# Experts that fetch token rows by a slot list, in place of token rows scattered into expert slots

**Profile.** The page is one execution under the profiler, slowest core; times in us unless marked ns, Lnnn a source line. Parts: engine busy times, 40 slices in busy tenths (PEclk is TensorE's granted clock), DMA queues, the critical chain, the costliest instruction groups (busy, mean ns, idle before and its releaser), DMA issues. The chain is left out here.

```text
span 1486.9 us, 21045 instructions
## 1 busy us (share of the span) xinstructions
PE 1217.5 (82%) x7224; PEld 1071.3 (72%) x7224; DVE 833.1 (56%) x1718; ACT 552.3 (37%) x1011; POOL 532.2 (36%) x396
## 2 busy tenths in 40 slices
PE   5799999999999999926768787473169799999995
PEld 3677787888988888815657666363058699999995
DVE  2465566555355555546678988470135565555562
ACT  3444446543311212112444434230034355555552
POOL 1222223211200000056642331217710267777786
PEclk9778889999999999968888998586579899999998
DMA  7001100000139911031010000143323466666563
GB/s 242 30 22 36 43 29 31 27 15 25 33 56 165 168 43 43 26 126 35 29 44 15 14 28 15 58 137 119 119 67 99 112 150 152 154 158 157 148 134 43
DMA packets 107260, 116.99 MB, mean 79 GB/s; under 512 B 12574, under 2 KB 98046, under 8 KB 107058
## 3 DMA queue, kind: packets, MB, share of 16 engines
q1 hardware_dynamic: 63954, 70.94, 15.5%
q0 software_dynamic: 21552, 33.91, 10.4%
q10 hardware_dynamic: 21680, 11.16, 5.6%
HBM read 69.29 MB, written 46.55 MB: 78 GB/s over the span
## 5 line engine op out<-in xcount | busy, mean ns | idle before, releaser
L2273 POOL DMA_INDIRECT out<-expert_out,ew_idx x80 | 139.9, 1749 | 50.1 <-DVE expert_out L2374 26.0
L2282 POOL DMA_INDIRECT ew_gains<-batch_gates,ew_batch x80 | 87.7, 1096 | 120.5 <-DVE ew_weight L2351 96.8
L243 PE MATMUL X<-expert_hin,ew_h 128*128 128x320 f32 (+1 forms) x384 | 121.6, 317 | 10.4 <-ACT expert_silu L1855 7.9
L1314 POOL DMA_INDIRECT gathered<-ffn_out,slots x32 | 34.9, 1090 | 236.7 <-POOLq L251 225.3
L244 PE MATMUL X<-expert_hin,ew_h 128*128 128x320 f32 (+1 forms) x384 | 119.3, 311 | 0.0
L245 PE MATMUL X<-expert_hin,ew_l 128*128 128x320 f32 (+1 forms) x384 | 119.0, 310 | 0.0
L649 ACT ACTIVATE f_parts<-X 128x512 fp32r<-128x512 f32 x66 | 35.9, 595 | 178.2 <-PE X L1152 178.2
L1144 PE MATMUL Y<-rw,f_hS 128*128 (+1 forms) x396 | 100.5, 402 | 0.0
L798 DVE TENSOR_TENSOR f_parts<-f_hid,f_parts 128x512 fp32r<-128x512 f32 x64 | 51.9, 814 | 84.2 <-ACT f_parts L570 52.8
L1162 PE MATMUL X<-rw,f_parts 128*128 (+1 forms) x264 | 93.9, 393 | 1.5 <-DVE f_parts L907 1.5
L2024 POOL DMA_INDIRECT expert_rows<-x,slot x64 | 63.6, 994 | 56.0 <-DVE x L2134 36.3
(11 more groups left out here) (394 smaller groups left out, 3532.6 us busy)
## 6 DMA issues: line engine op xcount, KB each, us to landing
expert_rows<-a_mem ACTq DMA_DIRECT2D x1, 10320.0 KB, 85.7
ew_rows<-expert_rows SPq DMA_DIRECT2D x16, 645.0 KB
ew_raw<-in_L_ffn_w_gate SPq DMA_DIRECT2D x16, 352.0 KB
ew_raw<-in_L_ffn_w_up SPq DMA_DIRECT2D x16, 352.0 KB
a_xn<-ffn_rows SPq DMA_DIRECT2D x33, 128.0 KB, 2.4
ffn_out<-f_hid SPq DMA_DIRECT2D x33, 128.0 KB, 1.7
staging<-in_L_ffn_w SPq DMA_DIRECT2D x8, 512.0 KB, 3.7
x_residual<-c_x SPq DMA_DIRECT2D x8, 512.0 KB, 2.9
```

What stands on the lines that cost most here:

```text
L243: pe.matmul(out, wh, xh, start=start, stop=False)
L2273: pool.indirect_dma_start(dram["out"], bass.IndirectOffsetOnAxis(idx[:, un.q, j:j + 1], 0), sw.out[:, un.q, j, :], None, compute_op=ALU.ad ...
L2282: pool.indirect_dma_start(gains[:, un.q, j, :], None, dram["gates"], bass.IndirectOffsetOnAxis(batch[:, un.q, j:j + 1], 0), bounds_check=B ...
```

**Timings so far.**

| what | value |
|---|---|
| median of 3 runs | 1491.19 us (1486.78 to 1493.4) |
| the profiled execution's own time | 1488.68 us |
| its span | 1486.9 us |
| mean granted TensorE clock | 0.891 |
| PE, DVE, ACT, POOL busy | 1217.5, 833.1, 552.3, 532.2 us |
| POOL row scatters, 64 | 63.6 us busy |
| POOL gate gathers, 80 | 87.7 us busy |
| POOL adds into `out`, 80 | 139.9 us busy |

**Reference program.**

```python
def _L1_ffn_ref(x, router_w, router_b, w_gate, w_up, w_down, sw_gate, sw_up, sw_down):
    ...
    C = int(np.ceil(CAP_FACTOR * NK / E))          # 640
    x_tokens = x.reshape(N, d)
    probs = jax.nn.softmax(x_tokens @ router_w + router_b, axis=-1)
    vals, idx = jax.lax.top_k(probs, K)
    vals = vals / (jnp.sum(vals, axis=-1, keepdims=True) + 1e-09)
    idx_flat, vals_flat = idx.reshape(NK), vals.reshape(NK)
    oh_e = jax.nn.one_hot(idx_flat, E, dtype=x.dtype)
    pos = (jnp.cumsum(oh_e, axis=0) * oh_e).sum(axis=1) - 1
    within = (pos < C).astype(x.dtype)
    ...
    expert_inputs = jnp.zeros((E, C, d), x.dtype).at[idx_flat, pos_c].add(x_pair)
    expert_outputs = jax.vmap(_mlp)(expert_inputs, w_gate, w_up, w_down)
    gathered = expert_outputs[idx_flat, pos_c] * (vals_flat * within)[:, None]
    output_tokens = gathered.reshape(N, K, d).sum(axis=1)
    return x + _mlp(x, sw_gate, sw_up, sw_down) + output_tokens.reshape(b, s, d)
...
h = _layernorm(x, axis=-1) * (1 + cb) + sb
x = x + gb * _L1_ffn_ref(h, ...)
```

**Modification.** Every token row in DRAM becomes `[h | gate row | two weights | two expert numbers]`, 516 floats. `h` and the gate rows are written during the attention, the picks by one DMA in the shared stage. The place of each token-expert pair is split into a lane and a tile; one-hots of both, in bf16, are made on VectorE in 8 groups of 8 (units 1 to 4) and multiplied on TensorE, which gives, for each of the 16x640 slots, the number of its token. The experts then fetch rows and gate rows together with 80 indirect DMAs, up to two units ahead in four buffers. The residual stream stays in SBUF: GpSimd adds the gated rows to it in the shared stage. The scatters, the zero fill, the row loads, the gate gathers, the stores and loads of `x_residual` and the hardware loops of both stages are gone; the index arithmetic per unit is gone too.

```diff
-ROW = D + 2
+HROW = 2 * D + 4
+NBUF = 4
+NSLOT = SLOTS // P
...
-            "rows": nc.dram_tensor("expert_rows", [SLOTS, ROW], F32).ap(),
-            "xres": nc.dram_tensor("x_residual", [B * S, D], F32).ap(),
+            "tokens": nc.dram_tensor("token_rows", [B * S, HROW], F32).ap(),
...
-                if i == 4:
-                    act.wait_ge(endv, EV(0, "zero"))
-                    act.dma_start(dram["rows"].rearrange("(p q) (i r) -> p (q i) r", p=P, i=2),
-                                  zeros.unsqueeze(1).to_broadcast([P, 2 * SLOTS // P, ROW // 2])).then_inc(zero_out, 16)
...
# attention, SyncE
+            sp.wait_ge(wv, WV(0, "gb"))
+            for b in range(B):
+                sp.dma_start(dram["tokens"][b * S:(b + 1) * S, D:2 * D].rearrange("(c p) d -> p c d", p=P),
+                             k["gbrow"][:, b:b + 1].to_broadcast([P, NC, D])).then_inc(gates_out, 16)
             def store(c):
-                sp.wait_ge(fp, FP(c, "x"))
-                sp.dma_start(dram["xres"]...[:, :, c, :], xp[:]).then_inc(stored, 16)
+                sp.wait_ge(fv, FV(c, "h"))
+                sp.dma_start(dram["tokens"]...[:, :, c, 0:D], h[:]).then_inc(stored, 16)
# attention, GpSimd, ScalarE, VectorE
-                pool.tensor_tensor(xp[:], h[:], k["gbrow"][:], ALU.mult).then_inc(fp, 1)
-                pool.tensor_tensor(xp[:], xp[:], x[:, :, c, 0:D], ALU.add).then_inc(fp, 1)
-                act.copy(x[:, :, c, 0:D], h[:]).then_inc(fa, 1)
-                reach(v, fa, FA(c - 1, "keep"))
+                reach(v, stored, 16 * c)
...
# Swiglu.run
-        with self.eng.Fori(1, self.units // 2 - 1) as i:
-            turn(Unit(i, 0), True, True)
-            turn(Unit(i, 1), True, True)
+        for u in range(self.units):
+            turn(Unit(u), u + 1 < self.units, u > 0)
...
-def load_expert_rows(sp, dram, pre, un):
-    sp.dma_start(pre["rows"][:, un.q], dram["rows"][bass.ds(un.u * CAP, CAP)].rearrange("(j p) r -> p j r", p=P)).then_inc(pre["rows_in"][un.q], 16)
+def gather_expert_rows(pool, dram, pre, un):
+    for j in range(CAP // P):
+        n = un.u * (CAP // P) + j
+        pool.indirect_dma_start(pre["rows"][un.r][:, j, :], None, dram["tokens"], bass.IndirectOffsetOnAxis(pre["from"][:, n:n + 1], 0),
+                                bounds_check=B * S - 1, oob_is_err=False).then_inc(pre["rows_in"][un.r], 16)
...
# shared stage, GpSimd
-            for kk in range(NK):
-                ...
-                for tt in range(NT):
-                    pool.indirect_dma_start(dram["rows"], bass.IndirectOffsetOnAxis(slot[:, kk, tt:tt + 1], 0), tiles[:, tt, :], None,
-                                            bounds_check=SLOTS - 1, oob_is_err=False).then_inc(sent[kk], 16)
+            def keep_base(un):
+                pool.wait_ge(sw.pre_t, sw.PT(un.u, "turn1"))
+                pool.tensor_tensor(rows[:, un.q], rows[:, un.q], k["gbrow"][:, un.pair:un.pair + 1, :].to_broadcast([P, 4, D]), ALU.mult).then_inc(base, 1)
+                pool.wait_ge(base, BS(un.u, "gated"))
+                pool.tensor_tensor(half(un), half(un), rows[:, un.q], ALU.add).then_inc(base, 1)
+            for u in range(6):
+                keep_base(Unit(u))
+            pool.wait_ge(rt_v, RV(0, "from"))
+            pool.wait_ge(picks_out, 16)
+            gather_expert_rows(pool, dram, pre, Unit(0))
+            keep_base(Unit(6))
+            gather_expert_rows(pool, dram, pre, Unit(1))
+            keep_base(Unit(7))
# shared stage, VectorE, units 1 to 4, two groups each
+        def mark(v, g):
+            q = g % 2
+            ...
+            for i, (kk, tt) in enumerate(group(g)):
+                lo, hi = lof[:, kk, tt:tt + 1], hif[:, kk, tt:tt + 1]
+                v.tensor_scalar(at_lane[:, q, i], lane[:], lo, None, ALU.is_equal)
+                v.tensor_scalar(at_tile[:, q, i, 0], lane[:, 0:NSLOT], hi, pnf[:, 0:1], ALU.is_equal, ALU.mult)
+                ins = v.tensor_scalar(at_tile[:, q, i, 1], lane[:, 0:NSLOT], hi, tnf[:, tt:tt + 1], ALU.is_equal, ALU.mult)
+            did(ins)
# shared stage, TensorE
+            def place(g):
+                pe.wait_ge(rt_v, RV(0, f"grp{g}"))
+                for i in range(GRP):
+                    ins = pe.matmul(X[:, 1, 0:2 * NSLOT], at_lane[:, g % 2, i], at_tile[:, g % 2, i].rearrange("p a n -> p (a n)"),
+                                    start=g == 0 and i == 0, stop=g == NGRP - 1 and i == GRP - 1)
+                ins.then_inc(rt_t, 1)
# expert stage, GpSimd
             def turn(un, after, before):
+                if un.u + 2 < E1:
+                    gather(Unit(un.u + 2))
                 if before:
                     add(un.last())
-                if after:
-                    gather(un.next())
# expert stage, VectorE
-                v.tensor_tensor(sw.out[:, un.q], sw.out[:, un.q], gains[:, un.q], ALU.mult).then_inc(gated, 1)
+                v.tensor_tensor(sw.out[:, un.q], sw.out[:, un.q], rows[un.r][:, :, D:2 * D], ALU.mult).then_inc(gated, 1)
```

More of the change, by code:

```diff
@@ L1251, in layer1_attention @@
         FV = Steps(LN_VEC + "scale h logits top topi kept".split())
-        FP = Steps(LN_POOL + ["gate", "x"])
-        FA, FT_ = Steps("hT keep"), Steps("hT logits")
+        FP = Steps(LN_POOL)
+        FA, FT_ = Steps("hT"), Steps("hT logits")
         block = s.enter_context(nc.Block())
@@ L1306, in _ @@
             sp.wait_ge(stored, 16 * NC)
+            sp.wait_ge(gates_out, 16 * B)
         @block.gpsimd
@@ L1887, in mul, with expert_inputs @@
                         ALU.subtract).then_inc(self.main_v, 1)
-def expert_inputs(sb, sem, s):
+def expert_inputs(sb, sem, s, k):
+    near = sb("ew_rows", [P, 2, CAP // P, HROW], F32, s)
+    far = k["x"][:].rearrange("p b c d -> p (b c d)")[:, 0:2 * (CAP // P) * HROW].rearrange("p (r j w) -> p r j w", r=2, w=HROW)
     return {
         "raw": sb("ew_raw", [P, 2, 2, T2, F1], F32, s), "rawd": sb("ew_rawd", [P, 2, 3, D], F32, s),
-        "rows": sb("ew_rows", [P, 2, CAP // P, ROW], F32, s),
+        "rows": [near[:, 0], near[:, 1], far[:, 0], far[:, 1]],
+        "from": sb("ew_from", [P, NSLOT], U32, s), "to": sb("ew_to", [P, NSLOT], U32, s),
         "sums": sb("shared_sums", [P, 2, 4, D], F32, s), "stored": [sem(f"sw_stored{q}", s) for q in range(2)],
-        "weights_in": [sem(f"ew_weights{q}", s) for q in range(2)], "rows_in": [sem(f"ew_rows{q}", s) for q in range(2)],
+        "weights_in": [sem(f"ew_weights{q}", s) for q in range(2)], "rows_in": [sem(f"ew_rows{r}", s) for r in range(NBUF)],
     }
@@ L1940, in shared_and_routing @@
         before = t("before", [P, NT, E1])
-        z, e2, val, pos, inside = t("z", [P, NT]), t("e2", [P, NT]), t("val", [P, NK, NT]), t("pos", [P, NK, NT]), t("inside", [P, NK, NT])
-        slotf, slot = t("slotf", [P, NK, NT]), t("slot", [P, NK, NT], U32)
+        z, e2, val, pos = t("z", [P, NT]), t("e2", [P, NT]), t("val", [P, NT]), t("pos", [P, NK, NT])
+        tile, over, lof, hif = (t(n, [P, NK, NT]) for n in ("tile", "over", "lof", "hif"))
+        picks = t("picks", [P, NT, 4])
+        GRP, NGRP = 8, NK * NT // 8
+        at_lane = t("at_lane", [P, 2, GRP, P], BF16)
+        at_tile = t("at_tile", [P, 2, GRP, 2, NSLOT], BF16)
+        ids, empty = t("ids", [P, NSLOT]), t("empty", [P, NSLOT])
         rows_in = [sem(f"sw_rows{q}", s) for q in range(2)]
-        stream_in, mixed = [sem(f"sw_stream_in{q}", s) for q in range(2)], sem("sw_mixed", s)
+        mixed, base = sem("sw_mixed", s), sem("sw_base", s)
+        BS = Steps("gated whole")
         MX, tail = Steps("gated whole"), sem("sw_mixed_last", s)
         wts_a, wts_v, rt_v, rt_a, rt_t, rt_p = (sem(n, s) for n in ("sw_split_act", "sw_split_vec", "slots_vec", "slots_act", "slots_pe", "slots_pool"))
-        sent = [sem(f"scattered{i}", s) for i in range(2)]
-        gates_out = sem("gates_stored", s)
+        picks_out = sem("picks_stored", s)
         stored = pre["stored"]
-        RV = Steps("sub gap ti oh0 oh1 cnt keep1 keep0 tot scan excl before prod pos inside z rz p2 sum rs v1 v2 w slotf over slot tok w0")
+        RV = Steps("lane pn tn sub gap ti picked oh0 oh1 cnt keep1 keep0 tot scan excl before prod pos t1 t2 t3 t4 lof hi0 over hi "
+                   "z rz p2 sum rs v1 v0 " + " ".join(f"grp{g}" for g in range(8)) + " ids0 ids from empty to")
         RA = Steps("exp e2 tri ones")
-        RT = Steps("count")
-        RP = Steps("tri0 tri ie tok w1")
+        RT = Steps("count " + " ".join(f"grp{g}" for g in range(8)))
+        RP = Steps("tri0 tri ie pn tn")
         block = s.enter_context(nc.Block())
-        tiles = x[:].rearrange("p b c r -> p (b c) r")
+        half = lambda un: x[:, un.pair, 4 * un.q:4 * un.q + 4, :]
         lgt = k["logits"][:].rearrange("p b c e -> p (b c) e")
@@ L1963, in load @@
             def load(un):
[L1964 to L1968, removed]
+                reach(sp, base, BS(un.u - 2, "whole"))
```

(119 more changed lines are left out.)

111 lines of the change are left out of this document (41 added, 70 removed).

**Effect.** Change in run time: -3.2%.

The kernel after takes 1438.87 us (median of 10 runs, 1436.85 to 1448.53) against 1488.13 us for the kernel before in the same session (10 runs, 1479.12 to 1495.27): a ratio of 0.968, with a 95% interval of 0.9651 to 0.971. The profiled execution has a span of 1434.5 us. The forecast was 1437 us.

A forecast was written before the change was run, and what follows sets the result against it. The prediction took waiting on the 64 row scatters in the shared stage as the main cost to remove: 1491 - 73 + 24 + 8 - 8 - 5 = 1437 us, with a range of 1405 to 1470 us.

The forecast's parts named there:

- 73 us: Shared stage: about 73 us of waiting, put down to the 64 row scatters, goes when they are removed.
- 24 us for the one-hots: Shared stage, four units: 192 one-hots take VectorE 48 us; each unit overruns by some 6 us, 24 us added.
- 8 us for the placing products: Shared stage: 64 placing matmuls on TensorE add about 8 us, estimated from 372 matmuls in 68 us.
- nothing for GpSimd's additions: Shared stage: the sum holds no term for GpSimd adding the gated rows.
- The 32 us charged: Shared stage: new work, 24 us for one-hots plus 8 us for placing matmuls.
- the half that was assumed: Shared units: VectorE busy 8.2 of 14.6 us, so 12 us more of one-hots overrun by only some 6 us.
- 8 us forecast: Expert stage: 80 fetches replace 80 gate gathers of 1.1 us and the loops' ends go; 8 us gained.
- 5 us forecast: Attention and zero fill: GpSimd and ScalarE lose attention work and the fill goes; 5 us gained.
- the 41 (73 - 32) forecast: Shared stage, net gain: 73 us of scatter waiting removed, less 24 us for one-hots and 8 us for placing matmuls.
- The way to slower that the prediction named: Expert stage: fetches and straight code stall 16 units by 4 us, half of 73 us returns: 1537 us; slower, chance 0.07.

**Why the total came out as forecast, and where it did not.**

The kernel gained 49.3 us in the medians (1488.13 to 1438.87), and 52.4 us in the two profiled executions. The forecast of 1437 us was met, but its parts did not all hold: that the total fits so closely is partly luck, since the shared stage gave less than forecast and the other stretches gave more.

**The main cause.** The largest gain, and more than the whole of the net one, comes from taking away 64 row scatters that GpSimd issued back to back beside the shared MLP. Left out alone, with all else as before, they shorten the shared stage from 203.4 to 129.0 us, by 74.4 us; the prediction had 73 us, from the matmuls that TensorE lacked in that stretch. The new work that takes their place gives 55.1 us of it back, since the stage after lasts 184.1 us.

**What of the scatters costs.** The prediction put the wait down to the scatters without saying how. It is neither the rows nor the loop. With every index out of bounds nothing was moved (1 GB/s), and the stage still took 206.5 us, in one execution. With the hardware loops written out it took 204.7 us. With the same 64 scatters writing the same rows, but at most two in flight, the third and later units took 13.5 to 13.6 us, as without scatters, and the whole kernel ran in 0.9757 of the time before. So the stall comes with GpSimd's unbroken issue of indirect DMAs. The profile shows two loads of code in the middle of the stall, of 0.6 us at 1028 us and 1.8 us at 1033 us; ScalarE was still waiting at 1088 us, so code loading is an unlikely cause, though no run excludes it. Whether it is the backlog of small completion packets, the number in flight or the pace of issuing was not tried apart and stays open.

**The term that was mis-sized: the new work of the shared stage, 24 us for the one-hots, 8 us for the placing products, nothing for GpSimd's additions.** Against the 129.0 us of the stage without scatters the new work costs 55.1 us, not 32. With the one-hots and products in place but GpSimd's additions left out the stage took 169.8 us, 41 us over 129.0; the additions add the other 14.3 us.

**A term left out: GpSimd against VectorE.** The prediction counted the additions as free. In the kernel as built, five of the 192 one-hots last 2.3 to 2.4 us in place of 0.25 to 0.30, each beside a GpSimd operation of 2.3 us or more. The Trainium skill, "SBUF — State Buffer", section "Who interferes with whom", says that VectorE's second pair of ports is GpSimd's only one and is held for a whole instruction, the other engine blocking fully; the trace agrees, 2.38 us beside 2.34. Without GpSimd's additions the longest of the first kind of one-hot operation is 0.252 us. With the additions in place and the one-hots and products left out, the stage took 137.6 us. So the two together cost more than each alone: beside the additions, the one-hots and products are worth 46.5 us (184.1 less 137.6).

**The price of the one-hots themselves.** No kernel had neither one-hots nor additions, so it is known only within bounds: 169.8 us less 137.6 or less 129.0 is 32 to 41 us. The 32 us charged are at the low end of this, and two errors in them partly cancel. The work was smaller than charged: eight blocks of 4.7 us are 37 us of VectorE, not 48, and the products kept TensorE busy for 6.3 us, not 8 (at the rate of 372 matmuls in 68 us, 64 of them would even be 12). But less of it fitted into VectorE's idle time than the half that was assumed. In three of the four units the first block, which stands where VectorE would mostly have waited for TensorE, delayed the next product by 2 us. The second stands before the input of the next unit and delayed VectorE's next product by 3.4 us with GpSimd's additions absent, by 6.3 us with them. TensorE waited for that input up to 8.0 us, and after one such wait its next six matmuls ran at a granted clock of 0.50, the lower of its two levels (1.2 GHz), one each 0.43 us against 0.23 at a clock of 1.00. The last part of each of these units was longer by 1.3 us or more as well. All told the four units took 24.4 to 28.0 us, against 14.7 or 14.8 without the one-hots.

**The expert stage: 8 us forecast, 13.2 measured.** The cause was right, its size was too small: the kernel before with its loops written out has an expert stage of 305.5 us against 318.1, the kernel after 304.9. The profiled kernels with loops lie between 318.1 and 327.9 us, those without between 303.8 and 308.1. Why the loop costs that is not shown. The merged fetches neither gained nor cost: 1038 to 1100 ns each against 1096 ns for a gate gather, and the stage is as long as with the loops alone written out.

**Attention and the rest: 5 us forecast, 19.9 in the profiled pair.** Of these the attention of layer 1 gives 6.4 us, and that is the change: 183.2 to 184.4 us in the five profiled kernels with the old attention, 175.7 to 176.8 in the three with the new one. The zero fill took 85.7 us to land beside a TensorE that was busy without a gap (75.9 of 75.9 us), and its removal shows no gain: the same stretch takes 75.9 us after. The first 10.7 us of the difference are not shown to belong to the change: five kernels with the same layer 0 code reached its first feed-forward store between 411.6 and 424.1 us, the three of after between 413.3 and 414.4. The profiled execution before was late there, though its total is that of the median; how these 10.7 us divide in the other executions is not known.

So the shared stage gave 22 us less than the 41 (73 - 32) forecast, and the expert stage, the attention and the difference in layer 0 gave 20 us more than their 13. The way to slower that the prediction named, fetches and straight code stalling each expert unit by 4 us, did not come: with the same DMA share (0.59 and 0.60) the stage became shorter.

**What to carry to other kernels.**

Before a long run of indirect DMAs is restructured away, let GpSimd wait so that only a few are in flight: here that alone, with the old algorithm, brought 0.9757 of the time (0.9676 to 0.9838) against 0.968 for the whole rewrite. Its shared stage, 166.9 us, is 17 us shorter than that of the rewrite; it lacks the written-out loops, which brought the old kernel 12.6 us in the expert stage. The two together were not run. An engine's idle time in a chain of dependent steps is room for new work only where nobody waits for what stands behind it: of two equal blocks in a unit, one added 2 us and the other 3.4 to 6.3. Count an off-path GpSimd operation at the VectorE operations that it will hold.

**What the runs showed of the hardware.**

- Without a pause, 64 indirect scatters of 0.97 us each hold up ScalarE and VectorE, after some 10 us without harm; TensorE waits for these two, and the stage is 74 us longer. A single ScalarE copy waited up to 24.1 us. It does not depend on whether rows are moved. In the expert stage, where GpSimd issues five adds and five gathers and then waits, no wait on an unnamed releaser or on "issue" is over 4.7 us.
- With the experts' loop in hardware the stage took 318.1 us, written out 305.5 us, though the work is the same.
- A VectorE operation of 0.24 us took 2.33 us when it met a GpSimd operation; VectorE's 128x512 subtraction took 1.53 in place of 0.69 us.
